# A sorted expert layer: split fp32r products replaced by plain fp32, hidden values computed already turned

## The chip, the cores and the metric

The kernel runs on all 8 cores of one Trainium2 chip, each with its own batch element in front and the same program. The metric is the device time of the slowest core, in microseconds. Engines are named as the profile names them: PE is TensorE (PEld its weight loads), DVE is VectorE, ACT is ScalarE, POOL is GpSimd, SP the engine whose queue issues most loads and stores.

## What is computed

Four pairs of layers (attention, then a feed-forward layer), each as `x = x + layer(layernorm(x))`, on an input of 8 x 256 x 128. The change is about the first feed-forward layer, and about what the first attention layer's block does on its behalf. That layer, cut from the reference (flat is the normalised input, 2048 tokens of D = 128; E = 8 experts, F = 512):

```python
logits = flat @ gate_w + gate_b
topv, topi = lax.top_k(logits, 2)
topw = jax.nn.softmax(topv, axis=-1)
routing = jnp.zeros_like(logits).at[jnp.arange(T)[:, None], topi].set(topw)

def body(acc, params):                      # once for each expert
    W1e, b1e, W2e, b2e, we = params
    h = jax.nn.gelu(flat @ W1e + b1e, approximate=False)
    out = h @ W2e + b2e
    return (acc + out * we[:, None], None)
```

Every core computes this layer for all 2048 tokens; the kernel computes only the two chosen experts of a token.

## The kernel before, in words

The program is a row of blocks, one per layer or pair of layers. A block gives each engine its own list of instructions, in the order in which the code writes them; engines meet only through semaphores, and a barrier of all engines stands between two blocks. No planner is at work: what stands ahead of an instruction on its engine goes first.

**First block** (`similarity_attention`): LayerNorm of 16 tiles of 128 tokens, turned by TensorE; similarity products (L644); then VectorE adds a key term (L557), takes maxima (L558), subtracts (L560), ScalarE takes exponentials (L615), VectorE sums and multiplies (L567, L569); TensorE turns the result (L655), forms products with the context (L665), and the output products (L685, L687, L691) that VectorE adds to X (L601). `keep_busy` (L472) is filler: products of the identity with itself, which keep TensorE busy while it would wait.

Between these stands the preparation of the expert weights, by `WeightSplit`. The DMA brings w1, whose row 0 holds the bias b1, and a copy of the true first row broadcast over the partitions. `fold` (L451, VectorE, four pieces of 128x1024) adds less0 times that row: less0 is 0 on partition 0 and -1 on the others. The kernel sets column 0 of the normalised x to 1, which carries the bias, and the fold makes up for the value that stood there, since a normalised row adds up to zero. `round` (L460, ScalarE, eight pieces) writes the value rounded to fp32r, and `subtract` (L466, three pieces on GpSimd, five on VectorE) what the rounding left. The weights then lie in RA as four planes for each expert: w1 high, w1 rest, w2 high, w2 rest.

**Second block** (`experts_and_attention`): LayerNorm again, routing, and sorting. `Sorting` gives each of the 4096 (token, choice) pairs a slot in 39 tiles (QT0) of 128 slots, each tile belonging to one expert, and a table `expert_i` says which. The normalised rows go to DRAM, and for each tile GpSimd gathers 128 rows with one indirect DMA (L945), through a ring of four buffers.

`TileFFN` then works on tile after tile. Before the change, for tile n:

- TensorE turns the gathered rows (L953); ScalarE rounds the turned tile to fp32r (L1018), and VectorE subtracts for the rest (L1046).
- TensorE forms the 128x512 inner values, tokens down the partitions, as three products: high x high, rest x high, high x rest (L962 to L964), with 512 columns each. ScalarE applies gelu (L1024).
- TensorE turns the four pieces of 128x128 (L971); ScalarE rounds them (L1030), VectorE subtracts (L1050).
- TensorE forms the output: for each of the four pieces high and rest, each against 256 columns, w2 high and w2 rest beside each other (L983, L984). VectorE copies one half and adds the other (L1057, L1059), and SP stores y (L1076).

The expert of a tile is known only at run time. TensorE loads the table into registers, 20 before tile 0 and 19 at tile 17, and an address instruction (ISA in the lists) sets the address of a weight operand from a register.

VectorE's list of this stage also holds `place_heads` (L1216 and L1227), work for the next attention layer, on tiles 3 to 18.

Of the kernel before, what the change touches and what calls it, by code (L numbers as in the profile page):

```python
# [43 lines left out]
WALL = E0 * 4 * F0  # L44
# [52 lines left out]
class Core:  # L97


    def __init__(self, nc, ctx, dram):  # L100
# [34 lines left out]
        whole = nc.alloc_sbuf_tensor_at("l0f_whole", [P, WALL], F32, offset=self.offset["RA"])[:]  # L135
        parts = nc.alloc_sbuf_tensor_at("l0f_parts", [P, WALL], F32R, offset=self.offset["RA"])[:]
        self.WF = whole.rearrange("p (e m f) -> p e m f", e=E0, m=4)
        self.WR = parts.rearrange("p (e m f) -> p e m f", e=E0, m=4)
        self.WRflat = parts
# [174 lines left out]
def loads(sp, k):  # L314
# [6 lines left out]
    sp.dma_start(k.gates[:, 2 * E2:], dram["gw3"]).then_inc(k.small_loaded, 16)  # L321
    for m in range(4):
        two = slice(2 * m, 2 * m + 2)
        sp.dma_start(k.WF[:, two, 1, :], dram["w1_0"][:, two, :]).then_inc(k.w1_loaded[m], 16)
        sp.dma_start(k.WF[:, two, 0, :], dram["w1_row0"][:, two, :].broadcast_to([P, 2, F0])).then_inc(k.w1_loaded[m], 16)
    sp.dma_start(k.ctxK, dram["ctxK"]).then_inc(k.l0x_loaded, 16)
    sp.dma_start(k.Wqv, dram["Wqv"]).then_inc(k.l0x_loaded, 16)
    sp.dma_start(k.WF[:, :, 3, :], dram["w2_0"].rearrange("p (e f) -> p e f", f=F0)).then_inc(k.w2_loaded, 16)
# [101 lines left out]
class WeightSplit:  # L430


    STEPS = 8

    def __init__(self, k):
        self.k = k
        self.folded, self.rounded = k.sem("l0f_w_folded"), k.sem("l0f_w_rounded")
        self.split, self.split_late = k.sem("l0f_w_split"), k.sem("l0f_w_split_late")

    def parts(self, m):  # L440

        k, two, at = self.k, slice(2 * (m % 4), 2 * (m % 4) + 2), 2 * (m // 4)
        return k.WF[:, two, at + 1, :], k.WR[:, two, at, :], k.WR[:, two, at + 1, :]

    def fold(self, dve, m):

        k, two = self.k, slice(2 * m, 2 * m + 2)
        dve.wait_ge(k.w1_loaded[m], 32)
        dve.wait_ge(k.zeroed, 9)
        whole = k.WF[:, two, 1, :]  # L450
        dve.scalar_tensor_tensor(whole, k.WF[:, two, 0, :], k.less0, whole, ALU.mult, ALU.add).then_inc(self.folded, 1)  # L451

    def round(self, act, m):

        if m < 4:
            act.wait_ge(self.folded, m + 1)
        else:
            act.wait_ge(self.k.w2_loaded, 16)
        whole, high, _ = self.parts(m)
        act.activation(high, whole, ACT.Copy).then_inc(self.rounded, 1)  # L460

    def subtract(self, eng, m, done):

        eng.wait_ge(self.rounded, m + 1)
        whole, high, rest = self.parts(m)
        eng.tensor_tensor(rest, whole, high, ALU.subtract).then_inc(done, 1)  # L466
# [8 lines left out]
def similarity_attention(k):  # L475
# [4 lines left out]
    split = WeightSplit(k)  # L480
# [37 lines left out]
    with nc.Block() as block:  # L518
# [6 lines left out]
        def _(pool):  # L525
# [9 lines left out]
            for m in range(3):  # L535
                split.subtract(pool, m, split.split)

        @block.vector
        def _(dve):
# [12 lines left out]
            for m in range(3):  # L552
                split.fold(dve, m)
# [11 lines left out]
            split.fold(dve, 3)  # L565
# [20 lines left out]
            for m in range(3, split.STEPS):  # L586
                split.subtract(dve, m, split.split_late)
# [19 lines left out]
        def _(act):  # L607
# [4 lines left out]
            for m in range(3):  # L612
                split.round(act, m)
# [4 lines left out]
            for m in range(3, 5):  # L618
                split.round(act, m)
# [10 lines left out]
            for m in range(5, split.STEPS):  # L630
                split.round(act, m)
# [266 lines left out]
class TileFFN:  # L898
# [37 lines left out]
    def hid_bank(self, n):  # L936
        return self.k.PS[:, self.TURN + n % 2, :]
# [1872 lines left out]
```

## Time and profile before

| | |
|---|---|
| runs | 510.97 us median of 3 (510.04, 510.97, 517.15) |
| profiled execution, span of the slowest core (core 2) | 511.8 us |
| spans of the 8 cores | 499.4 to 511.8 us |
| PE busy | 432.7 us (85%), 3226 matmul instructions |
| PE weight loads busy | 360.6 us (70%) |
| DVE busy | 366.1 us (72%), 865 instructions |
| ACT busy | 236.7 us (46%) |
| POOL busy | 193.6 us (38%) |
| HBM | 39.69 MB read, 3.87 MB written |

The profiled execution's own time is its span of the slowest core; times within a trace count from the start of that span. A busy share is a mean over stages with different limits. A plain fp32 product of 128x128 by 128x128 shows as two matmul rows in the trace (x2), a transpose as one, an fp32r product as one. "PEclk" is the granted clock of TensorE as a share of 2.4 GHz; a mean over a stretch can lie between the levels. The end of a matmul row is modelled; distances between starts are measured.

### The profile page before, as it was taken

To read this page: it belongs to the slowest core of one execution; us is meant where nothing else is said; L and a number is where in the kernel's file an instruction comes from. 1 tells how busy PE (TensorE), PEld (TensorE's weight loads), DVE (VectorE), ACT (ScalarE), POOL (GpSimd) and SP (SyncE) were. 2 spreads that over 40 slices of the span, in tenths; PEclk is the share of its full clock that TensorE was granted. 3 is DMA by queue.
4 is the path that set the end of the run, shared out by engine and by line. 5 is a ranking of instruction groups with operands and counts; after the bars stand their busy time and mean duration, and the time that the engine had idled before them with its cause. 6 is when DMAs were issued, how large, how long until landed. Compare 5 with 4: busy or idle time off the path is not lost. (4 is left out here: it accounts for less than half of the span.)

```text
span 511.8 us, 9052 instructions; the slowest of 8 cores (499.4 to 511.8 us)
## 1 busy us (share of the span) xinstructions
PE 432.7 (85%) x3226; PEld 360.6 (70%) x3226; DVE 366.1 (72%) x865; ACT 236.7 (46%) x415; POOL 193.6 (38%) x208
## 2 busy tenths in 40 slices
PE   5859968699999999999999596878798798799666
PEld 4758965489899988555555495866676675788666
DVE  5696948358766663799998577773589984566594
ACT  1437025256566641555555317651586533333442
POOL 3530000644444207756651047960005750100690
PEclk9779867799999997999999659798998999899897
DMA  7996030222222411110107940005919200000900
GB/s 159 262 291 209 1 83 3 31 58 63 58 59 57 48 43 39 30 27 22 32 22 219 305 140 3 1 0 156 305 45 249 81 1 1 0 1 15 313 8 10
DMA packets 23563, 44.14 MB, mean 86 GB/s; under 512 B 3824, under 2 KB 14000, under 8 KB 21600
## 3 DMA queue, kind: packets, MB, share of 16 engines
q1 hardware_dynamic: 21248, 38.91, 26.3%
q0 software_dynamic: 2272, 4.66, 4.7%
q8 instruction: 27, 0.44, 0.4%
q14 instruction: 16, 0.13, 0.1%
HBM read 39.69 MB, written 3.87 MB: 85 GB/s over the span
## 5 line engine op out<-in xcount | busy, mean ns | idle before, releaser
L945 POOL DMA_INDIRECT RB<-l0f_xn_rows,RB x39 | 37.1, 950 | 102.6 <-DVE RB L842 61.0
L472 PE MATMUL PS<-identf 128*128 128x128 f32 x446 | 64.5, 308 | 6.5 <-PEq L298 3.4
L472 PEld LDWEIGHTS PS<-identf 128*128 128x128 f32 x446 | 62.3, 223 | 8.6 <-issue 8.0
L2223 POOL TENSOR_TENSOR RW<-RW,RD 128x512 f32<-128x512 f32 x15 | 22.7, 1531 | 73.5 <-DMA RD<-l3f_kept 37.5
L1050 DVE TENSOR_TENSOR l0f_hid_rest<-PS,l0f_hid_high 128x512 fp32r<-128x512 f32 x39 | 27.0, 692 | 25.9 <-ACT l0f_hid_high L1030 25.8
L983 PE MATMUL PS<-l0f_parts,l0f_hid_high 128*128 x156 | 41.4, 300 | 1.0 <-DVE l0f_hid_rest L1050 0.9
L1236 POOL DMA_INDIRECT RB<-l0f_y_rows,RB x32 | 31.5, 984 | 25.3 <-DMA l0f_y_rows<-RB 17.8
L984 PE MATMUL PS<-l0f_parts,l0f_hid_rest 128*128 x156 | 38.2, 279 | 0.0
L1885 POOL TENSOR_TENSOR RB<-RW 128x1024 f32<-128x1024 f32 x16 | 30.9, 1966 | 5.9 <-ACT RW L1857 5.9
L1024 ACT ACTIVATE RB<-PS 128x512 f32<-128x512 f32 x39 | 23.4, 599 | 17.4 <-issue 11.1
L983 PEld LDWEIGHTS PS<-l0f_parts,l0f_hid_high 128*128 128x128 f32 x156 | 29.3, 188 | 1.7 <-issue 1.7
L984 PEld LDWEIGHTS PS<-l0f_parts,l0f_hid_rest 128*128 128x128 f32 x156 | 29.4, 189 | 0.0
L2184 ACT ACTIVATE RB<-PS 128x512 f32<-128x512 f32 (+1 forms) x33 | 19.2, 584 | 15.1 <-PE PS L702 9.3
L1030 ACT ACTIVATE l0f_hid_high<-PS 128x512 fp32r<-128x512 f32 x39 | 23.1, 593 | 1.6 <-PE PS L971 1.6
L1913 PE MATMUL PS<-identf,RB 128*128 128x128 f32 x128 | 18.6, 307 | 6.2 <-DVE RB L1837 6.1
L1376 ACT ACTIVATE RB<-RB 128x1024 f32<-128x1024 f32 x16 | 16.9, 1056 | 14.3 <-DVE RB L1303 14.3
L971 PE MATMUL PS<-identf,RB 128*128 128x128 f32 x156 | 23.4, 272 | 0.0
L971 PEld LDWEIGHTS PS<-identf,RB 128*128 128x128 f32 x156 | 19.5, 141 | 5.3
L1913 PEld LDWEIGHTS PS<-identf,RB 128*128 128x128 f32 x128 | 16.8, 159 | 7.7 <-DVE RB L1837 7.5
L2166 PE MATMUL PS<-XT,RA 128*128 128x256 f32 x64 | 17.7, 400 | 5.3 <-DVE RW L2196 5.3
L1297 DVE TENSOR_REDUCE RB<-PS 128x16 f32<-128x1024 f32 x16 | 19.5, 1219 | 3.0 <-PE PS L1425 3.0
L1837 DVE SCALAR_TENSOR_TENSOR RB<-RB,RW,PS 128x1024 f32<-128x1024 f32 x16 | 19.9, 1279 | 2.2 <-ACT PS L1869 2.2
(458 smaller groups left out, 1207.2 us busy)
## 6 DMA issues: line engine op xcount, KB each, us to landing
l0f_y_rows<-RB SPq DMA_DIRECT2D x39, 64.0 KB
l0f_whole<-in_w SPq DMA_DIRECT2D x4, 512.0 KB, 12.5
l0f_whole<-in_w_row SPq DMA_DIRECT2D x4, 512.0 KB, 13.8
l0f_whole<-in_w SPq DMA_DIRECT2D x1, 2048.0 KB, 20.2
RA<-in_wg SPq DMA_DIRECT2D x2, 1024.0 KB, 16.6
RA<-in_wu SPq DMA_DIRECT2D x2, 1024.0 KB, 19.3
RA<-in_wd SPq DMA_DIRECT2D x2, 1024.0 KB, 21.9
RC<-in_wg SPq DMA_DIRECT2D x2, 1024.0 KB, 9.4
```

The costliest lines, as they stand in the source:

```text
L472: pe.matmul(k.PS[:, bank, 0:P], k.identf[:], k.identf[:], start=True, stop=True)
L945: pool.indirect_dma_start(out=self.XG[n % self.RING], out_offset=None, in_=self.xn_rows, in_offset=bass.IndirectOffsetOnAxis(ap=z.index_u[ ...
L971: mm = pe.transpose(self.hid_bank(n)[:, bass.ts(c, P)], self.G[n % self.GRING][:, bass.ts(c, P)], self.k.identf[:])
L983: mm = pe.matmul(out, hh[:, bass.ts(c, P)], both, start=(c == 0), stop=False)
L984: mm = pe.matmul(out, hl[:, bass.ts(c, P)], both, start=False, stop=(c == K0 - 1))
L1024: act.activation(self.G[n % self.GRING], self.up_bank(n), ACT.Gelu).then_inc(self.acted, 1)
L1030: act.activation(self.HH[n % 2], self.hid_bank(n), ACT.Copy).then_inc(self.hh_ready, 1)
L1050: dve.tensor_tensor(self.HL[n % 2], self.hid_bank(n), self.HH[n % 2], ALU.subtract).then_inc(self.hl_ready, 1)
L1236: pool.indirect_dma_start(out=self.rows[t % self.RING][j], out_offset=None, in_=self.f.y_rows, in_offset=bass.IndirectOffsetOnAxis(ap=self ...
L1885: pool.tensor_tensor(*pair_scores(n, h), ALU.add).then_inc(added, 1)
L1913: mm = pe.matmul(gt[:, bass.ts(c, P)], A[h][:, bass.ts(c, P)], k.identf[:], start=(h == 0 and c % 4 == 0), stop=(h == NH - 1), is_transpos ...
L2223: eng.tensor_tensor(hid, hid, spread, ALU.mult).then_inc(done, 1)
```

## The change

The weights are no longer split. RA holds two planes for each expert (w1, w2) and the broadcast first rows apart. The four folds move from the first block into VectorE's list of the second, behind the normalisation. The first block loses its roundings and subtractions. On SP's queue the loads of ctxK and Wqv now come ahead of the eight loads of w1.

In the expert stage all products are plain fp32. The up product has the weights as its stationary operand and the turned x as the moving one, so that the inner values come out with F down the partitions, as the down product needs them; the turning of the hidden values goes, and so do the roundings and rests of x and of the hidden values. The stationary operand is read from a fixed buffer: VectorE copies the chosen expert's w1 (128x512) into one of three buffers for each tile, two tiles ahead (`fetch_w`); VectorE loads the expert table into its registers for this. The down product addresses w2 through TensorE's registers as before. ScalarE has only gelu left.

The diff, cut to its core:

```diff
-WALL = E0 * 4 * F0
+WALL = E0 * 2 * F0
...
+    sp.dma_start(k.ctxK, dram["ctxK"]).then_inc(k.l0x_loaded, 16)
+    sp.dma_start(k.Wqv, dram["Wqv"]).then_inc(k.l0x_loaded, 16)
     for m in range(4):
         two = slice(2 * m, 2 * m + 2)
...
-    sp.dma_start(k.ctxK, dram["ctxK"]).then_inc(k.l0x_loaded, 16)
-    sp.dma_start(k.Wqv, dram["Wqv"]).then_inc(k.l0x_loaded, 16)
...
-class WeightSplit:
...
+def fold_weights(dve, k, m, folded):
+
+    two = slice(2 * m, 2 * m + 2)
+    dve.wait_ge(k.w1_loaded[m], 32)
+    whole = k.WF[:, two, 0, :]
+    dve.scalar_tensor_tensor(whole, k.first_rows[:, two, :], k.less0, whole, ALU.mult, ALU.add).then_inc(folded, 1)
...
-            for m in range(3):
-                split.subtract(pool, m, split.split)
...
-            for m in range(3):
-                split.fold(dve, m)
...
-            split.fold(dve, 3)
...
-            for m in range(3, split.STEPS):
-                split.subtract(dve, m, split.split_late)
...
-            for m in range(3):
-                split.round(act, m)
...
 class TileFFN:
...
+    RING, XRING, GRING, WRING = 4, 3, 3, 3
...
+    def up(self, pe, n):
+        w, x = self.W1[n % self.WRING], self.XS[n % self.XRING]
+        pe.wait_ge(self.w1_ready, n + 1)
+        pe.wait_ge(self.xs_ready, n + 1)
         if n >= 2:
             pe.wait_ge(self.acted, n - 1)
+        for c in range(K0):
+            mm = pe.matmul(self.up_bank(n)[:, bass.ts(c, P)], w[:, bass.ts(c, P)], x, start=True, stop=True)
+        mm.then_inc(self.up_ready, 1)
+
+    def down(self, pe, n, e):
+        W, g = self.k.W0, self.G[n % self.GRING]
         pe.wait_ge(self.acted, n + 1)
         if n >= 2:
             pe.wait_ge(self.y_ready, n - 1)
         for c in range(K0):
+            mm = pe.matmul(self.out_bank(n), g[:, bass.ts(c, P)], W[:, bass.ds(e * (2 * F0) + F0 + c * P, P)],
+                           start=(c == 0), stop=(c == K0 - 1))
         mm.then_inc(self.down_done, 1)
...
         for n in range(QT0):
             if n == 17:
+                experts += self.chosen(pe, z, mybir.EngineType.PE, 20, QT0 - 20)
             if n + 2 <= last:
                 self.turn_x(pe, n + 2)
             if n + 1 <= last:
+                self.up(pe, n + 1)
+            self.down(pe, n, experts[n])
...
+    def keep_x(self, dve, n):
+        dve.wait_ge(self.xt_ready, n + 1)
+        if n >= self.XRING:
+            dve.wait_ge(self.up_ready, n - self.XRING + 1)
+        dve.tensor_copy(self.XS[n % self.XRING], self.x_bank(n)).then_inc(self.xs_ready, 1)
+
+    def fetch_w(self, dve, n, e):
+        if n >= self.WRING:
+            dve.wait_ge(self.up_ready, n - self.WRING + 1)
+        dve.tensor_copy(self.W1[n % self.WRING], self.k.W0[:, bass.ds(e * (2 * F0), F0)]).then_inc(self.w1_ready, 1)
+
+    def keep_y(self, dve, n):
         dve.wait_ge(self.down_done, n + 1)
         if n >= self.RING:
             dve.wait_ge(self.stored[n % self.RING], 16 * (n // self.RING))
+        dve.tensor_copy(self.Y[n % self.RING], self.out_bank(n)).then_inc(self.y_ready, 1)
+
+    def vector(self, dve, z, meanwhile):
         last = QT0 - 1
+        experts = self.chosen(dve, z, mybir.EngineType.DVE, 0, 20)
+        dve.wait_ge(self.folded, 4)
+        for n in range(2):
+            self.fetch_w(dve, n, experts[n])
+        for n in range(2):
+            self.keep_x(dve, n)
         for n in range(QT0):
+            if n == 17:
+                experts += self.chosen(dve, z, mybir.EngineType.DVE, 20, QT0 - 20)
             if n + 2 <= last:
+                self.fetch_w(dve, n + 2, experts[n + 2])
+                self.keep_x(dve, n + 2)
             meanwhile(dve, n)
+            self.keep_y(dve, n)
...
             norm_vector(dve, k, nm, own)
+            for m in range(4):
+                fold_weights(dve, k, m, f.folded)
             dve.wait_ge(nm.xt_turned, NB)
```

VectorE's list in the first block, from the end of the normalisation on. Before (l0f_whole is the expert weights, the l0x semaphores are the attention layer's own):

```order
L551 MEMSET RW 128x520
L451 SCALAR_TENSOR_TENSOR l0f_whole<-l0f_whole,RC 128x2x512 [waits zeroed,w1_loaded0]
L451 SCALAR_TENSOR_TENSOR l0f_whole<-l0f_whole,RC 128x2x512 [waits zeroed,w1_loaded1]
L451 SCALAR_TENSOR_TENSOR l0f_whole<-l0f_whole,RC 128x2x512 [waits zeroed,w1_loaded2]
L557 TENSOR_TENSOR RB<-PS,RW 128x1024 [waits l0x_key_stored,l0x_sim_ready]
L558 TENSOR_REDUCE RW<-RB 128x16 [waits l0x_vector]
L560 TENSOR_TENSOR RB<-RB,RW 128x1024 [waits l0x_max_ready]
L563 TENSOR_REDUCE RW<-PS 8x1 [waits l0x_mt_ready]
L564 TENSOR_SCALAR RW<-PS,RW 8x256 [waits l0x_vector]
L451 SCALAR_TENSOR_TENSOR l0f_whole<-l0f_whole,RC 128x2x512 [waits zeroed,w1_loaded3]
L567 TENSOR_REDUCE RW<-RB 128x16 [waits l0x_exped]
```

And now:

```order
L515 MEMSET RW 128x520
L519 TENSOR_TENSOR RB<-PS,RW 128x1024 [waits l0x_key_stored,l0x_sim_ready]
L520 TENSOR_REDUCE RW<-RB 128x16 [waits l0x_vector]
L522 TENSOR_TENSOR RB<-RB,RW 128x1024 [waits l0x_max_ready]
L525 TENSOR_REDUCE RW<-PS 8x1 [waits l0x_mt_ready]
L526 TENSOR_SCALAR RW<-PS,RW 8x256 [waits l0x_vector]
L528 TENSOR_REDUCE RW<-RB 128x16 [waits l0x_exped]
```

The four folds, each with its wait for a DMA, no longer stand between the layer's own instructions. They stand in the second block, between L220 (the 16 normalised tiles) and the wait for the turned tiles:

```order
L220 TENSOR_SCALAR XN<-X,mom 128x128 x15
L434 SCALAR_TENSOR_TENSOR RA<-RA,RC 128x2x512 [waits w1_loaded0]
L434 SCALAR_TENSOR_TENSOR RA<-RA,RC 128x2x512 [waits w1_loaded1]
L434 SCALAR_TENSOR_TENSOR RA<-RA,RC 128x2x512 [waits w1_loaded2]
L434 SCALAR_TENSOR_TENSOR RA<-RA,RC 128x2x512 [waits w1_loaded3]
L1461 MEMSET XN 128x16 [waits l0f_xt_turned]
L739 TENSOR_TENSOR RB<-PS,rows 128x128 [waits l0f_logits_ready]
```

TensorE's list for one tile of the expert stage. Before (the ISA rows set an address from a register):

```order
L953 MATMUL PS<-identf,RB 128x128 [waits l0f_xl_ready,l0f_gathered0]
L962 ISA [waits l0f_acted,l0f_xl_ready]
L962 MATMUL PS<-l0f_parts,l0f_x_high 128x512
L963 MATMUL PS<-l0f_parts,l0f_x_rest 128x512
L964 ISA
L964 MATMUL PS<-l0f_parts,l0f_x_high 128x512
L971 MATMUL PS<-identf,RB 128x128 [waits l0f_hl_ready,l0f_acted]
L971 MATMUL PS<-identf,RB 128x128 x3
L983 ISA [waits l0f_hl_ready]
L983 MATMUL PS<-l0f_parts,l0f_hid_high 128x256
L984 MATMUL PS<-l0f_parts,l0f_hid_rest 128x256
L983 ISA
```

And now:

```order
L896 MATMUL PS<-identf,RB 128x128 [waits l0f_xs_ready,l0f_gathered0]
L905 MATMUL PS<-RB 128x128 [waits l0f_acted,l0f_xs_ready,l0f_w1_ready]
L905 MATMUL PS<-RB 128x128 x3
L914 ISA [waits l0f_y_ready,l0f_acted]
L914 MATMUL PS<-RA,RB 128x128
L914 ISA
```

Before, the last three rows came four times in all with two products each; now an address instruction stands ahead of each of the four down products (L914), and the up products (L905) have none. The down product is of the tile just ahead of the up product's, where it was of the one before that.

## Rows read from the trace of the kernel before

**Rows 1.** The page's first line: the profiled execution's span.
```profile
span 511.8 us, 9052 instructions; the slowest of 8 cores (499.4 to 511.8 us)
```

**Rows 2.** Timeline of VectorE, first layer: start us, us, engine, line, operation, tiles, [idle before].
```profile
25.56 3.03 DVE L451 SCALAR_TENSOR_TENSOR l0f_whole<-l0f_whole,RC 128x1024 f32<-128x1024 f32 x1 [2.68 <-DMA l0f_whole<-in_w_row]
...
28.51 1.21 DVE L557 TENSOR_TENSOR RB<-PS,RW 128x1024 f32<-128x1024 f32 x1
...
31.00 2.18 DVE L560 TENSOR_TENSOR RB<-RB,RW 128x1024 f32<-128x1024 f32 x1
...
33.95 1.26 DVE L451 SCALAR_TENSOR_TENSOR l0f_whole<-l0f_whole,RC 128x1024 f32<-128x1024 f32 x1
...
36.67 1.23 DVE L569 TENSOR_TENSOR RB<-RB,RW 128x1024 f32<-128x1024 f32 x1
```

**Rows 3.** Timeline of ScalarE, first layer: the exponentials.
```profile
33.22 1.06 ACT L615 ACTIVATE RB<-RB 128x1024 f32<-128x1024 f32 x1 [2.25 <-DVE RB L560]
```

**Rows 4.** Timeline of TensorE, first layer.
```profile
17.98 3.79 PE L644 MATMUL PS<-RB,XT 128*128 128x64 f32 x32
...
31.41 6.92 PE L472 MATMUL PS<-identf 128*128 128x128 f32 x44
...
56.90 3.37 PE L472 MATMUL PS<-identf 128*128 128x128 f32 x24
```

**Rows 5.** Timeline of VectorE, end of the first layer and head of the second.
```profile
48.09 5.76 DVE L466 TENSOR_TENSOR l0f_parts<-l0f_whole,l0f_parts 128x1024 fp32r<-128x1024 f32 x5
...
62.25 4.20 DVE L222 TENSOR_SCALAR XN<-X,mom 128x128 f32<-128x128 f32 x16
...
73.11 0.29 DVE L786 TENSOR_TENSOR RB<-PS,rows 128x128 f32<-128x128 f32 x1 [3.10 <-PE PS L720]
```

**Rows 6.** Timeline of the load queue, the last mask.
```profile
34.96 0.58 SPq L335 DMA_DIRECT2D RC<-in_mask  x1
```

**Rows 7.** DMA issues: KB each, median us to landing.
```profile
RC<-in_mask SPq DMA_DIRECT2D x2, 64.0 KB, 6.7
```

**Rows 8.** Timeline of TensorE, one tile of the expert stage.
```profile
118.27 0.27 PE L953 MATMUL PS<-identf,RB 128*128 128x128 f32 x1
...
119.09 0.60 PE L971 MATMUL PS<-identf,RB 128*128 128x128 f32 x4
...
119.45 0.36 PE L983 MATMUL PS<-l0f_parts,l0f_hid_high 128*128 x1
...
120.47 0.27 PE L953 MATMUL PS<-identf,RB 128*128 128x128 f32 x1
```

**Rows 9.** Timeline of TensorE, plain fp32 products 128x128, first layer.
```profile
48.35 0.39 PE L685 MATMUL PS<-RB 128*128 128x128 f32 x2
...
50.14 1.06 PE L691 MATMUL PS<-RB,XT 128*128 128x128 f32 x8
```

**Rows 10.** Timeline of TensorE: tile 3, the second register load, the last product.
```profile
101.81 0.33 PE L953 MATMUL PS<-identf,RB 128*128 128x128 f32 x1 [1.93 <-DMA RB<-l0f_xn_rows,RB]
...
139.13 0.30 PE L953 MATMUL PS<-identf,RB 128*128 128x128 f32 x1 [1.03 <-issue]
...
188.12 0.28 PE L984 MATMUL PS<-l0f_parts,l0f_hid_rest 128*128 x1
```

**Rows 11.** Timeline of VectorE: two copies of one kind in the expert stage.
```profile
110.29 0.48 DVE L1216 TENSOR_SCALAR RW<-RD,head 128x512 f32<-128x512 f32 x1
...
115.00 0.65 DVE L1216 TENSOR_SCALAR RW<-RD,head 128x512 f32<-128x512 f32 x1
```

**Rows 12.** Costliest groups (page, 5): busy us, mean ns, idle before.
```profile
L945 POOL DMA_INDIRECT RB<-l0f_xn_rows,RB x39 | 37.1, 950 | 102.6 <-DVE RB L842 61.0
```

**Rows 13.** Stretches: busy us (instructions) of each engine, PEclk, DMA share, GB/s.
```profile
45.60:52.60 7.00, 7.00 (x65) 7.00 (x64) 6.79 (x13) 5.28 (x7) 0.00 (x0) 1.00 0.11 44
...
52.60:60.50 7.90, 7.67 (x60) 7.46 (x58) 7.81 (x25) 0.00 (x0) 0.00 (x0) 0.84 0.00 0
...
101.80:188.30 86.50, 84.42 (x611) 76.56 (x611) 58.22 (x162) 52.00 (x112) 31.54 (x34) 1.00 0.26 55
```

More of the change, by code:

```diff
@@ L906, in __init__ @@
         take = homes.take
[L908 to L912 removed]
         self.XG = [take(P) for _ in range(self.RING)]
         self.Y = [take(P) for _ in range(self.RING)]
+        self.XS = [take(P) for _ in range(self.XRING)]
         self.G = [take(F0) for _ in range(self.GRING)]
[L917 to L918 removed]
+        self.W1 = [take(F0) for _ in range(self.WRING)]
         s = lambda what: k.sem(f"{name}_{what}")
@@ L981, in down, with chosen @@
         for c in range(K0):
-            both = W[:, bass.ds(e * 4 + 2, 2), bass.ts(c, P)]
-            mm = pe.matmul(out, hh[:, bass.ts(c, P)], both, start=(c == 0), stop=False)
-            mm = pe.matmul(out, hl[:, bass.ts(c, P)], both, start=False, stop=(c == K0 - 1))
+            mm = pe.matmul(self.out_bank(n), g[:, bass.ts(c, P)], W[:, bass.ds(e * (2 * F0) + F0 + c * P, P)],
+                           start=(c == 0), stop=(c == K0 - 1))
         mm.then_inc(self.down_done, 1)
-    def tensor(self, pe, z):
-        nc, last = self.k.nc, QT0 - 1
-        pe.wait_ge(z.experts_ready, 1)
-        def load(first, count):
-            _, found = nc.values_load_multi_w_load_instructions(
-                z.expert_i[0:1, first:first + count], engines=[mybir.EngineType.PE], min_val=0, max_val=E0 - 1,
-                skip_runtime_bounds_check_because="a count of how many of seven ends a tile has reached")
-            return list(found)
-        experts = load(0, 20)
+    def chosen(self, eng, z, engine, first, count):
+        if first == 0:
+            eng.wait_ge(z.experts_ready, 1)
+        _, found = self.k.nc.values_load_multi_w_load_instructions(
+            z.expert_i[0:1, first:first + count], engines=[engine], min_val=0, max_val=E0 - 1,
+            skip_runtime_bounds_check_because="a count of how many of seven ends a tile has reached")
+        return list(found)
+    def tensor(self, pe, z):
+        last = QT0 - 1
+        experts = self.chosen(pe, z, mybir.EngineType.PE, 0, 20)
+        pe.wait_ge(self.k.w2_loaded, 16)
         self.turn_x(pe, 0)
         self.turn_x(pe, 1)
-        self.up(pe, 0, experts[0])
+        self.up(pe, 0)
         for n in range(QT0):
             if n == 17:
-                experts += load(20, QT0 - 20)
+                experts += self.chosen(pe, z, mybir.EngineType.PE, 20, QT0 - 20)
             if n + 2 <= last:
```

135 lines of the change are left out of this document (16 added, 119 removed).

## The prediction

> **What bounds the kernel now.** I read the page, then the chain of waits and the timelines of the first 200 us, then the stretches. The profiled execution spans 511.8 us on core 2 [rows 1], 0.8 above the median of the runs, 510.97. The reader is to see two places that the change touches.
>
> First layer: VectorE is the bound, and it is held by work for the next layer. TensorE's similarity products end at 21.77 [rows 4], but VectorE adds them only at 28.51: two folds of expert weights ran into its way, and a third started at 25.56, 2.68 us late behind its DMA, and took 3.03 [rows 2]. TensorE meanwhile waits, then runs filler products until 38.33 [rows 4].
>
> Expert stage: TensorE is the bound. A tile takes 118.27 to 120.47, 2.20 us without a gap [rows 8], the stage runs from tile 3 at 101.81 to the last product at 188.12 [rows 10], and the engine is busy for 84.4 of 86.5 us at a granted clock of 1.00 [rows 13]. VectorE is busy for 58.2, ScalarE 52.0, GpSimd 31.5 [rows 13].
>
> **The change, part by part.** *1. VectorE's queue in the first layer.* The folds, the roundings on ScalarE and the subtractions on VectorE and GpSimd go. The add that starts at 28.51 can start at about 21.85: 6.66 us. The subtraction at 31.00 takes 2.18, where the same shape takes 1.23 at 36.67 with GpSimd quiet [rows 2]; GpSimd's share of the splitting is gone: 0.95. The fold at 33.95 ends at 35.21, while the exponentials that its follower needs end at 34.28 [rows 2, 3]: 0.8 with the semaphore. So the normalising multiply ends at 29.5 and not at 37.90, 8.4 us earlier. TensorE's 44 filler rows start at about 24.7 then. They took 6.92 at a low clock [rows 4]; at the 0.112 us a row that fp32 rows take at 1.00 [rows 9] they are done by 29.6, level with their cover. The engine no longer stands idle before them, so I take the fast value. At the slow one they would end near 31.6, and 2 us of the gain would go.
>
> After that TensorE is its own bound up to its filler at 56.90 [rows 4], so this part moves as it is. The five subtractions at 48.09 (5.76 us) [rows 5] are behind that. What is late next is the masks: the last one is issued at 34.96 and such loads take 6.7 us [rows 6, 7], so VectorE, at the masks by about 39.7 (48.09 less 8.4), waits until 41.7. TensorE's last products end at 48.6 (56.9 and a little, less 8.4), and VectorE's last add has to follow those, so this costs nothing. The filler after 56.90 ends at 60.27 and sets the barrier, VectorE being as late: **8.4 us** for the layer. Bounds 5 (DMA stands in the way, slow filler) and 10 (the clock does not drop behind 52.6 [rows 13]). Two loads of 256 KB now go ahead of the eight weight loads on the SP queue; the weights are wanted later than before, so nothing pays.
>
> *2. Four folds in the second layer.* 1.26 us each with GpSimd quiet [rows 2], 5.0 us, behind XN, which ends at 66.45, and ahead of a wait that ends at 73.11 [rows 5]. Cover 6.6 us: nothing, except that the store of the normalised rows starts 1.5 us later, long before the gathers need it. Without that cover, where a faster clock brings the logits earlier, up to 1.5 us.
>
> *3. TensorE in the expert stage.* Before, a tile is one transpose, three fp32r rows of 512 columns (0.82 us with it, 118.27 to 119.09), four transposes (0.36), eight fp32r rows of 256 (1.02 to the next tile) [rows 8]. Now it is one transpose and eight plain products 128x128. Eight of these take 48.35 to 50.14, 1.79 us, two rows each, weight loads included [rows 9]; with 0.11 for the transpose, 1.90. From tile 3 on there are 36 whole tiles (68.4), one without a transpose (1.8), a last down product (0.9), 0.15 for the last gelu and 1.2 for the second register load (1.03 idle at 139.13 [rows 10]): 72.4 against 86.4. The last add and copy of y become one copy, 0.3 less. **14.3 us.** Bound from above: the address instruction that now stands ahead of each down product. Before, it stands ahead of every second row, and the rows come evenly; the first row behind it takes about 0.09 more at most. Four times that is 0.36 us a tile, 13 in all, and leaves 1.
>
> *4. VectorE in the expert stage.* Rest_x, rest_hidden and the halves go; in come the weight copy (128x512 between SBUF buffers), the copy of x, and one of y. The nearest row for the first takes 0.48 to 0.65 [rows 11]; the others are some 0.3. With the head's 0.65 on every other of tiles 3 to 17 a tile is at most 1.9 us, mostly 1.3, and the head's work lies ahead of a wait for the down product. The copies for tile n+2 are issued a whole tile before TensorE wants them, so they are hidden. The register load on VectorE (1.2 us) lies in the wait for the first gather, and at tile 17 beside TensorE's own. If a copy were late, up would be late by as much.
>
> *5. Gathers.* Each may start when its buffer's tile is turned, four tiles ahead (7.6 us now); GpSimd takes 0.95 for one [rows 12]. The 0.65 and the 0.48 in rows 11 differ, and 0.17 a copy is what I read as the price of the meeting; on GpSimd the mean stays 0.95. I take it as hidden.
> The Trainium skill, SBUF — State Buffer, section "SBUF: two separate sides", speaks against the change here: an fp32 copy between SBUF buffers holds the port pair that GpSimd needs to write a gather's descriptors, and either side waits for the other wholly. By it each copy could wait for a whole gather; the sum would lose what the third rival below gives. No row here shows so long a wait.
>
> *Sum:* 511.8 - 8.4 - 14.3 = 489.1 of span; against the median, 488.
>
> **Rivals.**
> *A. The clock falls in the expert stage.* Plain fp32 products ran back to back from 45.6; from 52.6 to 60.5 the granted clock was 0.84, and it had been 1.00 [rows 13]. So it lay between the engine's two levels, 1.2 and 2.4 GHz, while the fp32r stage in rows 13 kept the upper one for 86 us. The new stage is made of the kind that lost it. At that clock 1.90 becomes 2.3; for all but the first 7 us that is 15 us: 503. If it comes and goes, 495. Against it: the first layer also had its loads and ScalarE running just before. 0.30.
> The Trainium skill, TensorE: Matmul & The Clock Gate, section "Seeing it yourself", knows a current limiter that holds a die at 13/16, and by it the time would be 503 as well; but by that rule the stage before should have been held too, and its 1.00 disagrees.
>
> *B. The gain in the first layer is taken by something later*, such as filler at a low clock or loads: 492 to 497. 0.08.
>
> *C. The copy ring paces the stage.* VectorE waits 0.95 for a gather before each copy: 0.3 + 0.95 + 0.5 + 0.3 and gaps make 2.25 us a tile, 13 more: 501. Against it: 0.65 with a gather beside it. 0.05.
>
> *D. Slower.* TensorE can't load weights ahead across the address instruction, so each down product exposes a load and a drain, 0.27 us (a row's length less its spacing, 0.39 - 0.11 [rows 9]). Four a tile is 1.1, 40 in all: 529. It decides against the change from 0.6 us a tile on. Against it: the fp32r rows keep their pace with such instructions between pairs. 0.05.
>
> **How the numbers follow.** Forecast 0.52 at **488**, with 483 to 493 of its own. A measurement here tells 2% (10 us) from no change, so faster means below 500.7. Range **484 to 504**: it takes in A and C. Faster: the forecast, B, a quarter of A, half of C, 0.70; slower: D, 0.05; within 2%: 0.25.
>
> **What would show it.** VectorE's add of the similarities at about 22 and the barrier near 52; eight product pairs and a transpose each 1.9 us in the expert stage, at 1.00; no wait of TensorE for the copies; the stage some 72 us from tile 3. A granted clock near 0.81 there means A; copies of 0.9 us and more mean C; down products more than 0.25 apart at 1.00 mean D.

## The result, and the profile after

The changed kernel takes **489.47 us** (median of 4 runs, 488.24 to 495.43), where the kernel before took 510.5 beside it: ratio **0.959**, interval 0.955 to 0.964. The forecast was 488, its range 484 to 504. Its profiled execution spans 488.0 us on core 6, against 511.8 on core 2 [rows 1]. Some executions of a kernel are some per cent slower, at a lower clock on the cores of one die; ratios and intervals leave these out. Because different cores ended last, I read both kernels core by core too: the median core went from 504.0 to 482.5 us, 21.5 less.

Marks on VectorE and TensorE, each the start of an instruction, cut the program into pieces. The times are medians over the eight cores, worked out from each core's timeline; the last column is a second profile of the changed kernel.

| us | before | after | after, again |
|---|---|---|---|
| similarities' add starts | 27.9 | 22.4 | 21.8 |
| sorted index ready | 91.7 | 81.5 | 80.7 |
| from the index to the turning of tile 3 | 8.3 | 9.3 | 8.9 |
| from there to the last down product | 86.0 | 73.3 | 72.6 |
| from the index to the bias rows' add | 95.5 | 83.8 | 82.9 |
| from the next layer's last maximum to the end | 225.5 | 226.0 | 226.1 |

So there are two gains, 10.2 us up to the index and 11.7 in the expert stage, and the rest of the program gives back 0.5. This is the page of the changed kernel: its first line, and lines of the costliest groups.

```profile
span 488.0 us, 8886 instructions; the slowest of 8 cores (477.9 to 488.0 us)
...
L888 POOL DMA_INDIRECT RB<-l0f_xn_rows,RB x39 | 41.1, 1055 | 89.7 <-DVE RB L795 61.1
...
L905 PE MATMUL PS<-RB 128*128 128x128 f32 x312 | 42.7, 282 | 0.1
L914 PE MATMUL PS<-RA,RB 128*128 x312 | 41.3, 276 | 1.0 <-issue 1.0
...
L905 PEld LDWEIGHTS PS<-RB 128*128 128x128 f32 x312 | 39.4, 198 | 0.3 <-DVE RB L963 0.3
```

L905 is the up product, L914 the down product, 312 rows each: 39 tiles of eight. TensorE stood idle 0.1 us ahead of the one and 1.0 ahead of the other. A gather (L888) answers to [rows 12]: 1055 ns in the mean, where it was 950.

VectorE in the first layer, core 6, answering to [rows 2, 5]: start, us, engine, line, operation, tiles, [idle before and what ended it].

```profile
22.37 1.23 DVE L519 TENSOR_TENSOR RB<-PS,RW 128x1024 f32<-128x1024 f32 x1 [5.02 <-PE PS L597]
...
24.88 1.22 DVE L522 TENSOR_TENSOR RB<-RB,RW 128x1024 f32<-128x1024 f32 x1
...
28.77 1.23 DVE L530 TENSOR_TENSOR RB<-RB,RW 128x1024 f32<-128x1024 f32 x1
...
45.22 0.23 DVE L361 TENSOR_SCALAR RC<-RC 128x128 bf16<-128x128 int32 x1 [5.13 <-DMA RC<-in_mask]
```

The add waits for TensorE now (5.02 us) and not TensorE for it. The subtraction at L522 takes 1.22, and the multiply at L530 ends at 30.0. At the masks (L361) VectorE stands 5.13 us for a load.

TensorE, same core, answering to [rows 4]:

```profile
25.13 5.08 PE L440 MATMUL PS<-identf 128*128 128x128 f32 x44
...
48.31 2.84 PE L440 MATMUL PS<-identf 128*128 128x128 f32 x24
52.18 0.57 PE L440 MATMUL PS<-identf 128*128 128x128 f32 x3 [1.02 <-PEq L485]
```

The 44 filler rows take 5.08 us where they took 6.92. The last line stands behind the barrier: TensorE had nothing for 1.02 us, where on the cores whose barrier TensorE itself set (0, 1, 3, 4 and 5) it stood idle for 0.3. So here VectorE set the barrier, by 0.7 us, and not the filler.

Second layer, VectorE: the four folds and the first use of the logits, answering to the 3.10 us wait in [rows 5].

```profile
57.83 4.86 DVE L434 SCALAR_TENSOR_TENSOR RA<-RA,RC 128x1024 f32<-128x1024 f32 x4
62.64 0.27 DVE L739 TENSOR_TENSOR RB<-PS,rows 128x128 f32<-128x128 f32 x1
```

And TensorE from the head of the expert stage on, answering to [rows 8, 10]:

```profile
86.81 0.47 PE L896 MATMUL PS<-identf,RB 128*128 128x128 f32 x1 [0.76 <-DMA RB<-l0f_xn_rows,RB]
87.08 1.91 PE L905 MATMUL PS<-RB 128*128 128x128 f32 x8
...
91.34 0.27 PE L896 MATMUL PS<-identf,RB 128*128 128x128 f32 x1
91.44 1.06 PE L905 MATMUL PS<-RB 128*128 128x128 f32 x8
92.34 1.06 PE L914 MATMUL PS<-RA,RB 128*128 x8
93.23 0.27 PE L896 MATMUL PS<-identf,RB 128*128 128x128 f32 x1
```

A tile is 91.34 to 93.23, 1.89 us. But the first up product, the same eight rows, took 1.91 and not 1.06. The stretches of that core say why (the columns of [rows 13]):

```profile
82.00:90.00 8.00, 7.24 (x33) 6.73 (x33) 2.21 (x8) 0.87 (x2) 6.20 (x6) 0.50 0.19 43
92.00:165.00 73.00, 71.39 (x636) 70.64 (x638) 35.17 (x122) 23.27 (x38) 35.13 (x33) 1.00 0.27 65
```

The granted clock was 0.50 in the head, the lower level, 1.2 GHz, with TensorE busy for 7.24 of 8 us; before it the engine had been idle 2.00 us for VectorE's weights (L805). From 92 to 165 us it was 1.00.

### The profile page after: what moved, and what is told of

It is laid out like the page before. It is cut to its first block and busy times, and to the rows that moved or that the text cites. A ratio compares the mean times of both kernels' runs of the same rounds, so it can differ in the third digit from the quotient of the medians.

```text
span 488.0 us, 8886 instructions; the slowest of 8 cores (477.9 to 488.0 us)
## 1 busy us (share of the span) xinstructions
PE 417.0 (85%) x3265; PEld 352.2 (72%) x3265; DVE 333.5 (68%) x821; ACT 198.6 (41%) x329; POOL 191.2 (39%) x205
## 5 line engine op out<-in xcount | busy, mean ns | idle before, releaser
L888 POOL DMA_INDIRECT RB<-l0f_xn_rows,RB x39 | 41.1, 1055 | 89.7 <-DVE RB L795 61.1
L2138 POOL TENSOR_TENSOR RW<-RW,RD 128x512 f32<-128x512 f32 x15 | 23.3, 1574 | 72.2 <-DMA RD<-l3f_kept 38.3
L905 PE MATMUL PS<-RB 128*128 128x128 f32 x312 | 42.7, 282 | 0.1
L914 PE MATMUL PS<-RA,RB 128*128 x312 | 41.3, 276 | 1.0 <-issue 1.0
L905 PEld LDWEIGHTS PS<-RB 128*128 128x128 f32 x312 | 39.4, 198 | 0.3 <-DVE RB L963 0.3
L914 PEld LDWEIGHTS PS<-RA,RB 128*128 128x128 f32 x312 | 38.0, 192 | 1.2 <-issue 1.1
L969 DVE COPY RB<-PS 128x128 f32<-128x128 f32 x39 | 11.4, 291 | 37.8 <-PE PS L914 37.8
L2099 ACT ACTIVATE RB<-PS 128x512 f32<-128x512 f32 (+1 forms) x33 | 19.1, 581 | 11.7 <-PE PS L655 7.9
L1828 PE MATMUL PS<-identf,RB 128*128 128x128 f32 x128 | 18.5, 307 | 6.2 <-DVE RB L1752 6.1
L1290 ACT ACTIVATE RB<-RB 128x1024 f32<-128x1024 f32 x16 | 16.9, 1056 | 14.3 <-DVE RB L1217 14.3
L1828 PEld LDWEIGHTS PS<-identf,RB 128*128 128x128 f32 x128 | 16.7, 159 | 7.8 <-DVE RB L1752 7.5
L1348 PE MATMUL PS<-identf,RB 128*128 128x128 f32 x128 | 18.2, 288 | 3.5 <-ACT RB L1290 3.4
L2111 DVE TENSOR_TENSOR RW<-RB,PS 128x512 f32<-128x512 f32 (+1 forms) x27 | 18.0, 671 | 3.5 <-PE PS L655 2.1
L1784 ACT ACTIVATE PS<-RB 128x1024 f32<-128x1024 f32 x16 | 16.3, 1027 | 8.4 <-POOL RB L1800 4.3
```

What stands on the lines that cost most here:

```text
L888: pool.indirect_dma_start(out=self.XG[n % self.RING], out_offset=None, in_=self.xn_rows, in_offset=bass.IndirectOffsetOnAxis(ap=z.index_u[ ...
L905: mm = pe.matmul(self.up_bank(n)[:, bass.ts(c, P)], w[:, bass.ts(c, P)], x, start=True, stop=True)
L914: mm = pe.matmul(self.out_bank(n), g[:, bass.ts(c, P)], W[:, bass.ds(e * (2 * F0) + F0 + c * P, P)], start=(c == 0), stop=(c == K0 - 1))
L1828: mm = pe.matmul(gt[:, bass.ts(c, P)], A[h][:, bass.ts(c, P)], k.identf[:], start=(h == 0 and c % 4 == 0), stop=(h == NH - 1), is_transpos ...
L2111: dve.tensor_tensor(self.part(self.HID, n), self.part(self.G, n), self.bank(self.UP, n), ALU.mult).then_inc(self.multiplied, 1)
L2138: eng.tensor_tensor(hid, hid, spread, ALU.mult).then_inc(done, 1)
```

## The experiments

All times are beside runs of the kernel before on the same chip, ratios to it. Runs 5 and 11 have no ratio and are read by their traces. My theory: two separate gains, one from VectorE's queue in the first layer and one from TensorE's shorter tile, each limited by the engine that I named. Its rivals stand with each run.

**1. The changed kernel again.** No edit.

> The changed kernel once more, beside the others of this call. Theory (two separate gains: some 8.4 us in the first layer, where VectorE no longer folds and subtracts, and some 13 in the expert stage): about 489 us, ratio 0.957. Rival (part of the gain was a lucky execution, for its clock stood at 1.00 where the kernel before had 0.84): 493 to 497, and a granted clock under 0.9 somewhere in the stretch from 24 to 60 us on several cores.

486.85 us, ratio 0.958 (0.955 to 0.962). The clock was 1.00 again on all eight cores from 25 to 52 us, and on seven from 52 to 60 (0.95 on the other); the marks above agree within 0.9 us. The gain is not one lucky execution.

**2. The first layer's part alone**, on the kernel before.

```diff
-            for m in range(3):
-                split.subtract(pool, m, split.split)
-            for m in range(3):
-                split.fold(dve, m)
-            split.fold(dve, 3)
-            for m in range(3, split.STEPS):
-                split.subtract(dve, m, split.split_late)
...
-            for m in range(3):
-                split.round(act, m)
-            for m in range(3, 5):
-                split.round(act, m)
-            for m in range(5, split.STEPS):
+            for m in range(4):
                 split.round(act, m)
```

> The kernel before, with the first layer's part of the change alone. Left out: the folds, the five subtractions on VectorE, the three on GpSimd and four of the eight roundings; the other four stand at the end of ScalarE's queue, and the expert stage runs its old instructions, in the same number and shapes, on weights that are not split. The order of the loads is the old one. Theory: VectorE adds the similarities at 22 to 22.6 us and not at 28.5, the barrier comes 8 to 9 us earlier, and the time is 502 to 503 us, ratio 0.984. Rival (the first layer gained by the two loads that now go ahead of the weights, or by the clock): the barrier comes at most 3 us earlier, 508 or more.

502.01 us, ratio 0.988 (0.984 to 0.992). The median core adds at 22.0 us and has its index at 82.2, 9.6 us sooner than before; the stage behind it takes 95.2 us, as before (95.5). The order of the loads was the old one, so on the median core the gain isn't theirs. But in time the run shows only 6.7 us of the 9.6, and there the loads matter. TensorE of core 1, and its stretch behind that (the columns of [rows 13]):

```profile
34.73 7.19 PE L654 MATMUL PS<-RB 64*128 64x256 f32 x16 [3.50 <-DMA RB<-in_Wqv]
```

```profile
34.50:48.00 13.50, 12.87 (x66) 10.38 (x67) 5.90 (x16) 4.74 (x8) 0.00 (x0) 0.50 0.95 316
```

TensorE waited 3.50 us for Wqv, one of the two loads that the changed kernel puts ahead of the weights, and went on at 0.50; the index came at 90.1. On core 4, the slowest, the same wait was 0.89 us, the clock 0.50 behind it too, and the index came at 85.4. No core of the changed kernel waits there, in either profile. So with the old order some cores run into Wqv as soon as VectorE is no longer in the way, and the new order is part of what the slowest core gains; no run prices it alone. The prediction gave it no term.

**3. The folds back in the first layer**, in the changed kernel.

```diff
             own.mark(dve.memset(spread, 0.0))
+            for m in range(3):
+                fold_weights(dve, k, m, k.folded)
...
             dve.tensor_scalar(batt, PS[0:B, MT, 0:S], bmax, None, ALU.subtract).then_inc(bshift, 1)
+            fold_weights(dve, k, 3, k.folded)
...
-            for m in range(4):
-                fold_weights(dve, k, m, f.folded)
```

> The changed kernel with its four folds put back to where they were, three ahead of the similarities' add and one ahead of the row sums in the first layer. Theory (the third fold waits for its weight rows, and everything queued behind it on VectorE waits with it): the add starts at 27 to 29 us, TensorE's filler ends later by as much, and with 0.9 us given back in the second layer the time is 5 to 6 us over the changed kernel, about 494.5. Rival (the folds alone cost only their own 3.8 us and were mostly covered by TensorE; the subtractions and GpSimd's share did the harm): 489 to 491.

494.21 us, ratio 0.974 (0.970 to 0.979), 7.4 over run 1. VectorE of its slowest core:

```profile
19.13 5.63 DVE L435 SCALAR_TENSOR_TENSOR RA<-RA,RC 128x1024 f32<-128x1024 f32 x2 [0.75 <-DMA RA<-in_w_row]
27.27 1.28 DVE L435 SCALAR_TENSOR_TENSOR RA<-RA,RC 128x1024 f32<-128x1024 f32 x1 [2.51 <-DMA RA<-in_w_row]
28.47 1.22 DVE L523 TENSOR_TENSOR RB<-PS,RW 128x1024 f32<-128x1024 f32 x1
```

The third fold waits 2.51 us for its rows, and the add behind it starts at 28.47, as in [rows 2]. The median index is at 88.0, 7.2 later than in run 1. The clock has a part in that: TensorE, idle for longer ahead of its 44 filler rows, ran them in 7.76 us on this core, where they take 5.08 in the changed kernel. So four instructions of 1.3 us each, put where their data is late, hold 7 of the first layer's 10 us. That the subtractions and GpSimd's share hold the rest is a difference and not a measurement; no run takes them away alone. I had said 5 to 6.

**4. The small loads first.** In `loads`, the lines of b2, gw0, wa, mask1 and mask2 stand ahead of the eight weight loads and w2.

> The changed kernel with the small loads of the second layer (its bias rows, gate, attention weights and the two masks) put ahead of the eight weight loads. Theory (VectorE's 5.1 us wait for the masks in the first layer now sets the barrier, on the eighth core 8.1 us): no wait at the masks, barrier at 51.2 us and not at 52.2 on the seventh core, some 3 us earlier on the eighth, and 1 to 2 us less than the changed kernel in all. Rival (TensorE's last filler sets the barrier as it is, and later weights make the folds wait): no gain, or a loss of up to 2 us with a wait of VectorE ahead of its folds.

486.04 us, ratio 0.955 (0.951 to 0.959). The masks are reached at 38.7 to 39.8 us on seven cores and 41.9 on the eighth (core 4), where VectorE took them at 39.2 to 48.0, and it no longer waits for them. But the median index is at 80.7, as in run 1, and 81.5 in the first profile. What the wait cost was its tail: one core of the first profile, at 48.0, had its index at 85.8. Run 1, with the waits, had no such core (masks by 44.3, index 79.9 to 82.5), so the tail does not come in every execution. By time it can't be told from the changed kernel.

**5. Three weight copies in place of 39.** In `fetch_w` (TensorE's wait for the copies is changed to match in runs 5 to 7; here later up products read whatever weights the ring holds):

```diff
         if n >= self.WRING:
-            dve.wait_ge(self.up_ready, n - self.WRING + 1)
+            return
```

> The changed kernel with the weight copy only for its first three tiles; left out are the other 36 copies, and later up products read the ring as it is. Theory (the copies lie beside TensorE's 1.90 us a tile): the time of the changed kernel within 2 us, tile 1.90, and a gather on GpSimd back from 1.10 to 0.95 us where a copy ran beside it. Rival (copies or what they do to the gathers hold TensorE here and there): 2 to 4 us less.

502.78 us (492.68 to 516.69), no ratio. Runs 5 to 8 shared another chip, on which the kernel before took 515.95 (514.9 in the mean of the executions that the ratios rest on); at the ratio of run 1 the changed kernel would take 493.3 there, an estimate. The trace is plain: 72.2 us from tile 3 to the last down product on the median core (73.3 and 72.6 with the copies), and

```profile
L888 POOL DMA_INDIRECT RB<-l0f_xn_rows,RB x39 | 37.2, 953 | 95.4 <-DVE RB L795 64.1
```

a gather is back at 953 ns. The copies cost GpSimd 0.1 us each and TensorE at most 1.1 us in all; on cores without the stall of run 12, below, 0.3 (71.8 here on cores 4 to 7, 72.0 to 72.1 in run 1 on cores 0 to 3).

**6. Every copy twice**, and **7. every copy four times** (x is 2 or 4):

```diff
-        dve.tensor_copy(self.W1[n % self.WRING], ...).then_inc(self.w1_ready, 1)
+        for i in range(x):
+            if i:
+                dve.wait_ge(self.w1_ready, x * n + i)
+            dve.tensor_copy(self.W1[n % self.WRING], ...).then_inc(self.w1_ready, 1)
```

> The changed kernel with every weight copy made twice, the second behind the first's semaphore. VectorE is busy for 0.8 us a tile in the late stage and 1.05 in the early one; the second copy makes it 1.3 and 1.6. Theory: still under TensorE's 1.90, no change within 2 us. Rival (a copy waits for a whole gather, 0.95 us): 2.3 us a tile or more, 15 us over the changed kernel.

> The changed kernel with every weight copy made four times, each behind the one before. Theory (0.5 us for a copy and its semaphore): VectorE needs 2.3 us a tile in the late stage, 2.6 in the early one, paces the stage, and the time is 15 to 22 us over the changed kernel, with TensorE waiting for the copies. Rival (there is more slack than counted, or less through the gathers): under 8 or over 30 us.

Twice: 497.12 us, ratio 0.965 (0.961 to 0.968), with 73.3 us from tile 3 on, as in the first profile. By the ratios that is 3.4 us above the changed kernel, and the stage holds 0 to 0.7 of that. Much of the rest lies behind the stage, in code that the edit leaves alone: from the next layer's last maximum on the slowest core took 238.0 us, and that of run 8 235.3. I can't say why. Four times: 512.65, ratio 0.996 (0.993 to 0.999), 89.9 us from tile 3 on, 17 more. VectorE and TensorE there, core 3:

```profile
139.71 1.99 DVE L966 COPY RB<-RA 128x512 f32 x4
141.62 0.28 DVE L958 COPY RB<-PS 128x128 f32<-128x128 f32 x1
141.82 0.28 DVE L972 COPY RB<-PS 128x128 f32<-128x128 f32 x1
142.01 1.94 DVE L966 COPY RB<-RA 128x512 f32 x4
```

```profile
139.70 1.13 PE L905 MATMUL PS<-RB 128*128 128x128 f32 x8 [0.39 <-DVE RB L966]
140.66 1.06 PE L914 MATMUL PS<-RA,RB 128*128 x8
141.56 0.27 PE L896 MATMUL PS<-identf,RB 128*128 128x128 f32 x1
142.00 1.13 PE L905 MATMUL PS<-RB 128*128 128x128 f32 x8 [0.17 <-issue]
```

The copies stand end to end, a tile takes 2.30 us, and TensorE waits for the ring. The slack is where VectorE's count of work put it: one more copy a tile fits beside 1.90 us, three more don't.

**8. Fixed addresses in the down product.**

```diff
-W[:, bass.ds(e * (2 * F0) + F0 + c * P, P)]
+W[:, bass.ds((n % E0) * (2 * F0) + F0 + c * P, P)]
```

> The changed kernel with the down product on fixed addresses: it reads the weights of expert n mod 8 for tile n, so what is left out are the choice of the expert there and the four address instructions a tile. Theory (they run beside the products): tile 1.90, no change within 2 us. Rival (each costs up to 0.09 us): 1.55 us a tile, 13 us less.

It reads the second weights of expert n mod 8. 492.64 us, ratio 0.957 (0.954 to 0.960); 72.2 us from tile 3 on, the changed kernel less 0.4 to 1.1. Even by the larger figure, 156 address instructions cost 1.1 us in all, 7 ns each.

**9. Filler ahead of the expert stage**, and **10. filler and the small loads first**:

```diff
+            keep_busy(pe, k, 7, 20)
             z.count(pe)
             at.project(pe)
-            keep_busy(pe, k, 4, 6)
+            keep_busy(pe, k, 4, 10)
             z.inverse(pe)
+            keep_busy(pe, k, 4, 8)
             sums.turn(pe, z)
```

> The changed kernel with filler products in the three idle stretches of TensorE ahead of the expert stage: 20 behind the logits (5.2 us idle now), 4 more ahead of the inverse products (1.1 us), 8 behind them (2.0 us). Theory (the stage starts on a cold engine: from the index to tile 3 it takes 9.3 us at half the clock on most cores, but 7.9 on the core whose clock had risen): the first products run 0.22 us each and not 0.45, tile 3 turns 7.9 us behind the index, and the time is 1 to 2 us under the changed kernel. Rival (the gathers set the head's pace anyway, or the filler stands ahead of the count products): 0 to 2 us more.

> Both edits: the small loads ahead of the eight weight loads, and the filler. Theory (they act in different places and add): the masks are not waited for, tile 3 turns 7.9 us behind the index, and the time is 2 to 3 us under the changed kernel, ratio to the kernel before 0.951 to 0.954. Rival (a gain in the head is taken back where the later stages wait): the same as with the loads alone, 0.955 or more.

490.85 us, ratio 0.961 (0.957 to 0.966), and 491.19, 0.964 (0.960 to 0.968): no gain, and the second is rather slower than run 4. It did what it was meant to on some cores (tile 3 turns 7.7 to 7.9 us behind the index on cores 1, 2, 3, 4 and 6 of run 9), but the slowest of them, core 3, had its index at 83.7. But look at TensorE and VectorE of the slowest core of run 10, and its stretch from 62 to 66 us:

```profile
62.31 6.91 PE L440 MATMUL PS<-identf 128*128 128x128 f32 x40
```

```profile
69.92 0.17 DVE L761 TENSOR_SCALAR RB<-PS 128x8 f32<-128x8 f32 x1 [3.15 <-PE PS L835]
```

```profile
62.00:66.00 4.00, 4.00 (x20) 4.00 (x20) 3.65 (x13) 0.00 (x0) 0.00 (x0) 0.50 0.70 164
```

The clock stood at 0.50 in there although TensorE was busy for all 4.00 us, and had had no idle stretch over 0.30 us since the barrier at 51.95; the work just ahead were the logits' products, 8 columns each. 20 filler products, sized at 0.22 each for an idle stretch of 5.2, took 6.91; the count products stood behind them, and VectorE waited 3.15 us for these instead of 0.96. The index came at 83.4 us on the median core. The rival was right.

**11. The folds in the wait for the masks** (ahead of `additive_masks` in the first layer).

```diff
+            for m in range(4):
+                fold_weights(dve, k, m, k.folded)
             additive_masks(dve, k)
```

> The changed kernel with its four folds moved from the second layer into VectorE's wait for the masks in the first, loads as they are. Theory (the folds, 4.9 us, end 0.9 us behind the logits in the second layer and fit into the wait of up to 5 us in the first): VectorE takes the logits 0.9 us sooner after the barrier, the barrier stays, and the time is 0 to 1 us less. Rival (they run over the wait, where it is short, and push the last add): the barrier comes up to 1 us later and nothing is gained.

489.0 us (485.51 to 503.53), no ratio. Index at 80.6 on the median core, as in run 1: what the folds no longer cost behind the barrier they cost ahead of it (masks at 44.3, not 42.5). Inconclusive for less than a microsecond.

**12. The small loads first, and four filler products.** The edit of run 4, and `keep_busy(pe, k, 4, 4)` behind the inverse products.

> The small loads ahead of the eight weight loads, and only 4 filler products, behind the inverse products: 1.8 us at half the clock, so they fit into the 2.0 us of idle time even there, where the 20 of the earlier run did not fit into theirs. Theory (that run lost 3 us because its first filler ran at half the clock and held the count products up; its last filler did bring the clock back sooner): the index stays at 80.5 to 81 us, tile 3 turns 8 to 8.5 us behind it and not 9.3, and the time is up to 1 us under the run with the loads alone, ratio 0.953 to 0.955. Rival (the last filler does nothing for the clock): tile 3 at 9.3, ratio as with the loads alone.

488.5 us, ratio 0.958 (0.954 to 0.963). Index at 80.8; tile 3 turns 9.1 us behind it: the clock did not come back sooner on most cores, and nothing is gained. Where it did (core 0, 7.9 us), the way from tile 3 on took 73.9 us, with a stall of 1.56 us that the profile lays to nothing.

That stall isn't the filler's. The first profile has one on each of cores 4 to 7; on core 7:

```profile
100.53 0.60 ACT L948 ACTIVATE RB<-PS 128x512 f32<-128x512 f32 x1 [2.50 <-remote]
...
101.33 1.13 PE L905 MATMUL PS<-RB 128*128 128x128 f32 x8 [1.71 <-issue]
```

ScalarE and VectorE began at 100.5 and 100.4 there with their inputs done, and TensorE waited for them. In each of the fourteen profiles but run 7's, where the copies pace the stage, the kernel before included, two to four cores lose 0.3 to 2.1 us so, within some four tiles behind tile 3, and always cores of one die (0 to 3 before and in runs 5, 6 and 8 to 12, 4 to 7 in the others). Its cause stays open. No version beat the changed kernel by more than its interval.

## Why the forecast came out, point by point

**First layer, 8.4 us with bounds 5 and 10: right up to the barrier, small behind it.** The add was put at about 21.85 and came at 22.37; the multiply was to end at 29.5 and ended at 30.0; the 44 filler rows were done at 30.2, where I had 29.6. Run 3 shows which work had been in the way. Between the slowest cores of the two profiles the barrier came 8.5 us sooner (60.71 to 52.17), but the index 10.5, since the stretch from the barrier to the logits' first use shrank too, from 12.4 (60.71 to 73.11 [rows 5]) to 10.5 us (52.17 to 62.64). That was my bound of 10 and not my value. The 0.84 of [rows 13] was, on core 2, a stretch at 1.00 and then a steady 0.81:

```profile
54.00:68.80 14.80, 14.20 (x105) 13.73 (x105) 11.66 (x45) 1.91 (x4) 0.00 (x0) 0.81 0.01 2
```

Cores 0 to 3 stood at 0.81 there for 15 us and cores 4 and 5 for 9; the changed kernel kept 1.00 on core 6. Where the kernel before had 1.00 behind the barrier (cores 4, 5 and 7), the stretch took 9.6 us, and so it is now 0.9 longer, the price of the folds. In the mean of the eight cores the barrier came 8.9 us sooner and the index 9.1. No other profile has 0.81 in the first layer; but there is only one profile of the kernel before, so it is not shown that the change took the 0.81 away.

**The masks: missed.** The step "VectorE waits until 41.7" took an issue at 34.96 and 6.7 us of landing [rows 6, 7]. On core 6 VectorE took them at 45.22, 8.7 us behind this issue:

```profile
36.54 0.88 SPq L334 DMA_DIRECT2D RC<-in_mask  x1
```

Over the cores it took them at 39.2 to 48.0, and all but core 0 had to wait. The conclusion "costs nothing" held on six cores and failed on two: on core 6 the barrier was VectorE's, by 0.7 us, and core 7, by 3.7, had its index 4 us behind the others. I read one core's issue and landing, and both differ by core; run 4, with the masks ahead of the weights in the queue, removed the wait.

**The folds in the second layer: the bound's case, not the value.** They cost 0.9 us, for they ended behind the last logits, because the faster clock that brought these earlier took the cover away. I had 0, up to 1.5.

**TensorE in the expert stage: the tile right, the head missed.** 1.89 to 1.90 us against 1.90; from tile 3 on 72.2 to 73.9 us on the eight cores against 72.4, and 72.0 to 72.1 on cores 0 to 3 of run 1, which have no stall. But the index-to-bias stretch gained 11.7 to 12.6 us and not the 14.3 of the sum. The term "from tile 3 on: 72.4 against 86.4" hid an assumption that the head ahead of it keeps its length. Part of the rest is there: it grew from 8.3 to 9.3 us on the median core, for its first two up products ran at 1.2 GHz for most of their time, 1.91 and 1.60 us where one takes 1.06. Before, the head's products were fewer (three rows to an up product), and its tiles waited for gathers. Core 2, from which I read, had lost 1.93 us there to one gather [rows 10] and did not show it. The other part is in the two figures themselves: the 86.4 (86.3 by the rows) held 1.0 us of the stall of run 12, and cores 4 to 7, without it, took 85.3 to 85.6; and the 72.4 had no term for it, nor for the late gather below. Without both the stage gained 13.4 us from tile 3 on, where the sum had 14.0. On the median core it went from 86.0 to 73.3.

So the total was right partly by luck, by two errors that cancel: on the median core the first part gave 1.8 us more, the second 2.6 less.

**VectorE in the stage: right.** Its copy took 0.42 us, under the 0.48 to 0.65 of [rows 11]. Runs 5, 6 and 7 show it hidden, with room for one more.

**Gathers: dearer, and hidden but for the last.** I had the mean stay at 0.95; it went to 1.055, 1.10 beside a copy:

```profile
92.09 0.94 POOL L888 DMA_INDIRECT RB<-l0f_xn_rows,RB  x1 [0.31 <-issue]
...
98.79 1.09 POOL L888 DMA_INDIRECT RB<-l0f_xn_rows,RB  x1 [0.76 <-PE PS L896]
```

On the slowest core that costs nothing. But on cores 0, 1, 2 and 5 of the first profile the last tile's gather landed 0.17 to 0.99 us late for TensorE, in spite of its 7.6 us of lead. Core 2:

```profile
159.47 0.33 PE L896 MATMUL PS<-identf,RB 128*128 128x128 f32 x1 [0.99 <-DMA RB<-l0f_xn_rows,RB]
```

That did not happen in run 5, nor in run 3, which has all copies, so the copies are not shown to be its cause. The Trainium skill, SBUF — State Buffer, section "SBUF: two separate sides", calls the shared port pair an exclusive lock and "not a bandwidth split". The trace shows a contention between the two engines, but 0.15 us of it on the gather and none on the copy, 0.42 us with a gather beside it or without; no copy waited for a whole gather.

**Rivals.** A (clock): both profiles of the changed kernel had 1.00 on all eight cores from 92 to 162 us, so it did not occur (in the edited ones it was 0.96 at the lowest, on three cores of runs 2 and 3). By the 13/16 rule of the Trainium skill, TensorE: Matmul & The Clock Gate, section "Seeing it yourself", it should have, and the trace disagrees for this stage, though a clock of 0.81 does occur elsewhere in these traces. B: excluded by the unchanged 226 us at the end. C: excluded by run 5; run 7 shows what it would have looked like. D: excluded by run 8.

## What to carry to other kernels

An in-order engine's queue is delayed by the latest input of any work that stands in it, not by that work's length: four preparations for the next layer, 5 us of work placed among the current layer's own steps, cost 7 us, for one of them waited for its load. Freeing a queue uncovers the next late input: look for it (here Wqv, then the masks) on every core. Plain fp32 products beat the three-part split here, a tile 1.90 us against 2.20, as the split also needed transposes on the same engine; price the tile by rows on the bound engine and then check its start-up separately, on several cores. Size filler for the lower clock, or leave it out where real work stands behind it.

## What the runs showed of the hardware

- The granted clock can be 0.50 while TensorE is busy: 7.24 of 8 us in the first profile's head, behind an idle stretch of 2.00, and 4.00 of 4.00 in run 10, with none over 0.30 ahead.
- A dense stage of plain fp32 on all eight cores kept 1.00 for 73 us. On the chip of runs 5 to 8 it kept 1.00 too, while a later layer ran at 0.78 on some cores (four of eight in run 6), which I take for the reason that times there are some 7 us longer. Core 0 of run 6:

```profile
92.00:160.00 68.00, 66.45 (x590) 65.80 (x589) 48.80 (x151) 20.19 (x34) 35.84 (x33) 1.00 0.33 67
345.00:430.00 85.00, 78.88 (x343) 65.17 (x342) 60.31 (x107) 40.31 (x71) 26.80 (x18) 0.78 0.19 51
```

- A granted clock of 0.81, for 9 to 158 us in all on a core, fell on pairs of neighbouring cores and not die by die: cores 0 to 5 in the kernel before, 0, 1, 6 and 7 in run 6, 6 and 7 in run 11, 0 and 1 in run 12.
- An address instruction ahead of each fp32 product costs TensorE no more than 7 ns.
- The landing of a small load behind 6 MB of weights differed by 7 us between cores of one execution (the seven cores that waited took the masks at 40.5 to 48.0 us).
